# A four-layer attention and feed-forward stack: the order of all steps taken from a table, and filler products left out

**Profile.** How to read it: one execution, slowest core, us unless ns; L and a number is a source line. 1 busy time by engine, 2 the same in 40 slices (tenths; PEclk the granted TensorE clock), 3 DMA queues, 4 the chain that set the end, 5 groups by cost and what they waited for, 6 DMA issues and landing times.

```text
span 1400.8 us, 25935 instructions
## 1 busy us (share of the span) xinstructions
PE 1210.6 (86%) x9020; PEld 842.7 (60%) x9108; DVE 924.0 (66%) x2503; ACT 830.4 (59%) x1562; POOL 546.1 (39%) x1089
## 2 busy tenths in 40 slices
PE   5988989988999989898899987798888988878887
PEld 3666667666777757665576654365554655545554
DVE  2666766664555558867467789967959677785533
ACT  4656555554565436554465655467777686777763
POOL 4222253555443275655443262133332232322224
PEclk8999999999999999999999999999999999999999
DMA  5655422224665442312566562211312012111000
GB/s 165 191 178 172 152 77 61 61 76 128 177 180 155 140 127 86 99 50 65 171 189 194 166 191 80 63 42 46 84 46 68 17 46 68 54 54 45 8 8 16
DMA packets 98351, 140.01 MB, mean 100 GB/s; under 512 B 12336, under 2 KB 79792, under 8 KB 98224
## 3 DMA queue, kind: packets, MB, share of 16 engines
q1 hardware_dynamic: 90192, 105.58, 25.3%
q0 software_dynamic: 8032, 32.78, 8.2%
HBM read 65.43 MB, written 22.54 MB: 63 GB/s over the span
## 4 chain that ended last, share of the span: by engine, by line
PE 39%; DVE 24%; ACT 15%; POOL 10%; issue 9%; DMA 2%; another core or an unknown queue 0%; SPq 0%; DVEq 0%; ACTq 0%; POOLq 0%
PE ps L946 10%; DVE neg_max L1621 4%; PE ps L1166 3%; PE ps L1069 3%; PE ps L938 3%; DVE bn L1505 3%; PE ps L988 3%; PE ps L967 3%; ACT q_st L1394 2%; ACT xn L1336 2%; ACT probs L1382 2%; POOL rstd L1931 2%; PE ps L954 2%; PE ps L1130 2%; PE ps L1173 2%
## 5 line engine op out<-in xcount | busy, mean ns | idle before, releaser
L1382 ACT ACTIVATE probs<-ps 128x384 f32<-128x384 f32 (+1 forms) x512 | 274.2, 542 | 195.4 <-PE ps L991 66.9
L1621 DVE TENSOR_REDUCE neg_max<-ps 128x2 f32<-128x512 f32 x256 | 173.4, 681 | 128.1 <-PE ps L967 68.4
L1618 DVE TENSOR_REDUCE tri<-ps 128x3 f32<-128x384 f32 x256 | 139.8, 550 | 110.8 <-PE ps L970 91.1
L1928 POOL TENSOR_SCALAR var_eps<-mv 128x2 f32<-128x2 f32 (+1 forms) x115 | 27.3, 237 | 473.1 <-DVE mv L1508 457.7
L967 PE MATMUL ps<-k_st,q_st 96*128 96x256 bf16 (+1 forms) x1024 | 184.9, 262 | 24.6 <-DVE neg_max L1621 10.5
L988 PE MATMUL ps<-q_st,k_st 104*128 104x256 bf16 (+1 forms) x1024 | 185.1, 262 | 8.7 <-ACT q_st L1394 4.3
L1394 ACT ACTIVATE q_st<-ps 8x1024 bf16<-8x1024 f32 x128 | 130.2, 1017 | 21.5 <-PE ps L1050 14.6
L1069 PE MATMUL ps<-probs,v 128*32 128x256 f32 (+1 forms) x2048 | 125.3, 362 | 12.7 <-ACT probs L1382 12.3
L967 PEld LDWEIGHTS ps<-k_st,q_st 96*128 96x128 bf16 x1024 | 98.4, 99 | 56.6 <-DVE neg_max L1621 16.5
L988 PEld LDWEIGHTS ps<-q_st,k_st 104*128 104x128 bf16 x1024 | 92.6, 99 | 60.5 <-issue 20.8
L931 PE MATMUL ps<-diag_s,ident_b 128*128 128x512 bf16 x407 | 102.1, 386 | 22.7 <-DVE ring L1832 6.5
(11 more groups left out here) (273 smaller groups left out, 2708.9 us busy)
## 6 DMA issues: line engine op xcount, KB each, us to landing
k_st<-parts SPq DMA_DIRECT2D x192, 128.0 KB
q_st<-parts SPq DMA_DIRECT2D x192, 128.0 KB
x_rows<-wo SPq DMA_DIRECT2D x10, 768.0 KB, 5.6
ctx_t<-in_ctx_t SPq DMA_DIRECT2D x16, 256.0 KB, 3.0
ring<-x_rows SPq DMA_DIRECT2D x31, 128.0 KB
y_rows<-ring SPq DMA_DIRECT2D x31, 128.0 KB
xn_t<-x_rows SPq DMA_DIRECT2D x31, 128.0 KB
y_rows<-vec SPq DMA_DIRECT2D x31, 128.0 KB
```

Of the source, the lines that this page charges most:

```text
L1382: nc.scalar.activation(probs[:, (hg % 2) * HPG + h4, 0:width], tile_of(key)[:, 0:width], ACT.Exp, scale=SCALE).then_inc(*tile_drained(key))
L1618: V.tensor_reduce(tri[:, hg, h4, :], tile_of(key)[:, 0:3 * P].rearrange("p (j t) -> p j t", t=P), AX.X, ALU.max, negate=True).then_inc(*ti ...
L1621: V.tensor_reduce(neg_max[:, hg, h4, :], tile_of(key).rearrange("p (j t) -> p j t", j=SJ), AX.X, ALU.max, negate=True).then_inc(*tile_drai ...
```

**Old kernel.**

- time, median of 3 runs: 1398.17 us (1397.73 to 1398.83)
- span of the profiled execution: 1400.8 us
- instructions: 25,935
- mean granted TensorE clock: 0.981
- HBM traffic over the span: 63 GB/s

**Computes.**

```python
def reference(x, ctx_1024, mask_BxSxS2_ik0, ...):
    ...
    x = x + _L0_xattn_ref(_layernorm(x, axis=-1), ctx_1024, ctx_1024, L0_xattn_Wq, L0_xattn_Wk, L0_xattn_Wv, L0_xattn_bv, L0_xattn_Wo, L0_xattn_bo)
    x = x + _L0_ffn_ref(_layernorm(x, axis=-1), L0_ffn_weight)
    x = x + _L1_xattn_ref(_layernorm(x, axis=-1), ctx_1024, ctx_1024, ...)
    x = x + _L1_ffn_ref(_layernorm(x, axis=-1), L1_ffn_gate_w, L1_ffn_w_gate, L1_ffn_w_up, L1_ffn_w_down, L1_ffn_ws_gate, L1_ffn_ws_up, L1_ffn_ws_down)
    x = x + _L2_xattn_ref(ctx_1024, _layernorm(x, axis=-1), mask_BxSxS2_ik0, ...)
    x = x + _L2_ffn_ref(_layernorm(x, axis=-1), L2_ffn_w_gate, L2_ffn_w_up, L2_ffn_w_down)
    x = x + _L3_xattn_ref(_layernorm(x, axis=-1), ctx_1024, ctx_1024)
    x = x + _L3_ffn_ref(_layernorm(x, axis=-1), L3_ffn_qweights, L3_ffn_scales, L3_ffn_biases, L3_ffn_lora_a, L3_ffn_lora_b, ...)
    return x
```

**Change tried.** The formulas and `IDLE`'s entries go. Each part of a step on one engine now is a step of its own, and the table `AT` gives, for each of 627 lanes of such steps, the time of every step in tenths of a microsecond; the steps of all lanes are issued in the order of these times. The table has 5,092 entries, from 0.9 us to 1129.8 us. By the same reading the old formulas go from -48.0 us (the first norm) to 1241.2 us (the last store). The times only order the instructions and choose PSUM banks; nothing waits for a time. Semaphore waits that the old order made needless are added, above all for the two halves of `probs` and of `o_raw`. The `IDLE` products were full 128x512 products of bf16. The arithmetic that is used, its engines, its shapes and its transfers stay.

```diff
-TIME = (32.0, 42.0)
-LEAD = (7, 7)
-SECOND_AT = 16 * TIME[0] + 9.0
-START = {item: n * TIME[0] if n < 2 * B else SECOND_AT + (n - 2 * B) * TIME[1] for item, n in SLOT.items()}
-TILE_AT = [START[1, (g + 1) * NB - 1] + TIME[0] + 42.0 for g in range(GROUPS)]
-TILE_STEP = (3.5, 2.8)
-MERGE_AT, MERGE_STEP = [TILE_AT[g] + GT * TILE_STEP[g] + 12.0 for g in range(GROUPS)], (8.5, 8.5)
-LOW_AT = MERGE_AT[1] + 10.0
-LORA_AT = max(LOW_AT, START[2, 2] + TIME[1] + 2.0) + 2.0
-ROUND_AT = (START[1, B - 1] - 20.0, START[1, B - 1] + TIME[0] + 14.0)
...
+def two_groups_before(L, b, hg):
+
+    if hg > 1:
+        return L, b, hg - 2
+    n = SLOT[L, b] - 1
+    return (*ORDER[n], hg + 2) if n >= 0 else None
...
-IDLE = {
-    "turn_max": {(0, 0, 3): 2, (1, 5, 2): 20, (1, 6, 3): 8, (1, 7, 2): 5, (2, 5, 0): 3, (2, 6, 0): 3,
-        (2, 7, 0): 3, (3, 5, 0): 5},
...
-def heads(part, half):
-
-    order = HALVES[half]
-    T, lead = TIME[half], LEAD[half]
-    for u in range(-lead, len(order) * H):
-        t = START[order[0]] + u * T / H
-        yield t
-        if u >= 0:
-            part.score(*order[u // H], u % H)
-        if u + lead < len(order) * H:
-            part.maxima(*order[(u + lead) // H], (u + lead) % H)
-        yield t + 0.6
-        if u >= 0:
-            part.exp(*order[u // H], u % H)
-        if u + lead < len(order) * H:
-            part.reduce(*order[(u + lead) // H], (u + lead) % H)
+AT = (
+    (336, 339, 347, 352, 375, 389, 398, 401, 427, 443, 454, 459, 482, 496, 501, 509, 521, 535, 537, 548, 562, 593, 607, 609,
...
+DRAIN = 6
+
+IDLE = {}
...
+def scores(part):
+    for L, b in ORDER:
+        for h in range(H):
+            yield
+            part.score(L, b, h)
+
+
+def exponents(part):
+    for L, b in ORDER:
+        for h in range(H):
+            yield
+            part.exp(L, b, h)
+
...
-def norm(part, p, b, t):
-
-    wait = (3.4, 5.8, 6.8) if p[1] in "01" else (5.0, 6.6, 7.6)
-    yield t
+def norm(part, p, b):
+    yield
     part.ln(p, b)
-    yield t + wait[0]
+    yield
+    part.ln_power(p, b)
+    yield
     part.apply(p, b)
-    yield t + wait[1]
+    yield
     part.turn(p, b)
-    yield t + wait[2]
+    yield
     part.turned(p, b)
 
...
-    due = {n: (next(lane), n) for n, lane in enumerate(lanes)}
-    while due:
-        t, n = min(due.values())
-        clock[0] = t
-        later = next(lanes[n], None)
-        if later is None:
-            del due[n]
-        else:
-            due[n] = (max(t, later), n)
...
+def program(part, clock):
+
+    lanes = lanes_of(part)
+    for lane in lanes:
+        next(lane)
+    for t, n in sorted((t, n) for n, times in enumerate(AT) for t in times):
+        clock[0] = t / 10
+        next(lanes[n], None)
 
...
-            if use == "c" and min(map(free_at, among))[0] > clock[0]:
+            if use == "c" and min(map(free_at, among))[0] > clock[0] and all(free_at(n)[0] <= clock[0] for n in lent):
                 among += banks["m"]
             bank = bank_of[key] = min(among, key=free_at)
+            lent.discard(bank)
+            if use == "c" and bank in banks["m"]:
+                lent.add(bank)
             if bank in held_by:
                 pe.wait_ge(*drained[bank].at(held_by[bank]))
             held_by[bank] = key
             drained[bank].step(key)
+            for _ in range(IDLE.get(key, 0)):
+                nc.tensor.matmul(ps[:, bank, :], ident_b[:, :], diag_s[:, :, :, :].rearrange("p l j t -> p (l j t)"), start=True,
+                                 stop=True, skip_group_check=True)
             return ps[:, bank, :]
...
+                    before = two_groups_before(L, b, hg)
+                    if h4 == 0 and before:
+                        act.wait_ge(*pv_done.at(before))
...
```

More of the change, by code:

```diff
@@ new lines, with row_maxima, reductions @@
+DRAIN = 6
[10 more added lines that the diff above has]
+            part.exp(L, b, h)
+def row_maxima(part):
+    for L, b in ORDER:
+        for h in range(H):
+            yield
+            part.maxima(L, b, h)
+def reductions(part):
+    for L, b in ORDER:
+        for h in range(H):
+            yield
+            part.reduce(L, b, h)
@@ L179, in head_group @@
     part.output(L, b, hg)
-    yield t + 6.4
+    yield
     part.normalise(L, b, hg)
 def keys(part, L, b):
-    j = START[L, b] - (time_of(L) if (L, b) != (0, 0) else 1.5 * time_of(L))
-    yield j + 0.6
+    yield
     part.k_out(L, b)
-    yield j + 2.8
+    yield
     part.k_hi(L, b)
-    yield j + 2.0
+    yield
     part.k_rest(L, b)
+    yield
+    part.k_low(L, b)
+    yield
+    part.k_stack(L, b)
 def stacks(part, L, b):
-    j = START[L, b] - time_of(L)
-    yield j + 5.0
+    yield
@@ L199, in stacks, with values_first @@
     part.q_out(L, b)
-    yield j + 6.4
+    yield
     part.q_hi(L, b)
-    yield j + 8.0
+    yield
     part.q_rest(L, b)
-    yield j + 8.2
+    yield
+    part.q_low(L, b)
+    yield
+    part.q_stack(L, b)
+def values_first(part, L, b):
+    yield
     part.v_out(L, b)
-    yield j + 11.8
+    yield
     part.v_take(L, b)
-def norm(part, p, b, t):
-    wait = (3.4, 5.8, 6.8) if p[1] in "01" else (5.0, 6.6, 7.6)
-    yield t
+def norm(part, p, b):
+    yield
     part.ln(p, b)
-    yield t + wait[0]
+    yield
+    part.ln_power(p, b)
+    yield
@@ L216, in norm, with add_bias @@
     part.apply(p, b)
-    yield t + wait[1]
+    yield
     part.turn(p, b)
-    yield t + wait[2]
+    yield
     part.turned(p, b)
[L223 to L233, removed]
+def add_bias(part, L, b):
+    yield
+    part.add_bias(L, b)
 def before_first(part, b):
-    j = START[0, b]
     if b > 2:
-        yield j - 3 * TIME[0]
+        yield
         part.load(0, b)
-    yield from norm(part, "l0a", b, j - 1.5 * TIME[0])
+    yield from norm(part, "l0a", b)
@@ L243, in before_first @@
     yield from stacks(part, 0, b)
 def project(part, L, b):
-    t = START[L, b] + time_of(L) + 6.2
-    wait = (1.0, 6.6, 5.0) if L < 2 else (1.4, 3.2, 2.0)
-    yield t
+    yield
     part.project_in(L, b)
-    yield t + wait[0]
+    yield
     part.projected(L, b)
-    yield t + wait[1]
+    yield
     part.project_out(L, b)
-    yield t + wait[2]
+    yield
     part.project_add(L, b)
 def between_first(part, b):
-    t = START[0, b] + TIME[0] + OUT[0]
     yield from project(part, 0, b)
-    yield from norm(part, "l0f", b, t)
@@ L264, in between_first @@
-    yield t + NORM[0]
+    yield from norm(part, "l0f", b)
+    yield
     part.ffn0(b)
-    yield t + NORM[0] + 0.8
+    yield
     part.ffn0_add(b)
-    yield from norm(part, "l1a", b, t + NORM[0] + 3.2)
+    yield from norm(part, "l1a", b)
     yield from stacks(part, 1, b)
 def after_first(part, b):
-    t = START[1, b] + TIME[0] + OUT[0]
     yield from project(part, 1, b)
-    yield from norm(part, "l1f", b, t)
-    t += NORM[0]
-    yield t
+    yield from norm(part, "l1f", b)
+    yield
@@ L279, in after_first @@
     part.logits(b)
-    yield t + 1.6
+    yield
     part.route(b)
-    yield t + 3.4
+    yield
+    part.route_exp(b)
+    yield
     part.weigh(b)
-    yield t + 5.6
+    yield
     part.count(b)
-    yield t + 6.6
+    yield
     part.seen(b)
-    yield t + 7.4
+    yield
     part.allot(b)
-    yield t + 9.4
+    yield
     part.rows_begin(b)
-    yield t + 11.4
+    yield
     part.rows_at(b)
-    yield t + 13.4
+    yield
+    part.allotted(b)
+    yield
     part.place(b)
-    yield t + 13.8
@@ L297, in after_first @@
-    part.allotted(b)
-    yield t + 16.0
+    yield
     part.scatter(b)
 def shared_experts(part, b):
[L304 to L317, removed]
+    for e in range(E, ES):
+        yield
+        part.up(e, b)
+        yield
+        part.shared_tanh(e, b)
+        yield
+        part.shared_mult(e, b)
@@ L318, in shared_experts, with fills, routed @@
+    yield
     part.shared_down(b)
-    yield s + 9.6
+    yield
     part.shared_add(b)
-def routed(part):
+def fills(part):
     for n in range(12):
-        yield 24.0 + 9.0 * n
+        yield
         part.fill(n)
[L328 to L332, removed]
-def tile(part, i):
[L337 to L341, removed]
+def routed(part, g):
+    yield
+    part.tile_experts(g)
+    yield
+    part.assign(g)
+    yield
+    part.assigned(g)
@@ L342, in tile, with tile_weights @@
+def tile_weights(part, i):
+    yield
+    part.gather(i)
+def tile(part, i):
+    yield
+    part.tile_load(i)
+    yield
     part.tile_turn(i)
-    yield t + 6.8
+    yield
     part.tile_turned(i)
-    yield t + 7.6
+    yield
     part.tile_up(i)
-    yield t + 9.2
+    yield
     part.tile_tanh(i)
-    yield t + 9.8
+    yield
     part.tile_mult(i)
-    yield t + 11.4
+    yield
     part.tile_down(i)
-    yield t + 12.4
+    yield
     part.tile_out(i)
-    yield t + 13.0
+    yield
     part.tile_store(i)
@@ L359, in merge @@
 def merge(part, b):
-    g, n = divmod(b, NB)
-    t = MERGE_AT[g] + n * MERGE_STEP[g]
-    yield t
+    yield
     part.fetch(b)
-    yield t + 6.0
+    yield
     part.merge(b)
 def early(part):
```

(317 more changed lines are left out.)

201 lines of the change are left out of this document (98 added, 103 removed), and 750 rows, old and new, of the table AT.

**Estimate beforehand.** TensorE was taken to bound the kernel, though not at its limit (busy 1210.6 of 1400.8 us). The table's 1129.8 us times 1.085 gives 1226 us, plus a little for the clock: 1235 us, between 1155 and 1350 us.

**Outcome.** Run time went down by 10.8%.

The changed kernel takes 1245.62 us (median of 4 runs, 1244.47 to 1251.56) against 1398.5 us before: a ratio of 0.8918, with a 95% interval of 0.8895 to 0.8941. It takes 10.8% less time.

What follows compares the result with a forecast made beforehand.

Steps and rivals of the forecast that it cites:

- 292 us lie open to a better order: Whole kernel, TensorE: 190 us idle and 102 us of filler, 292 us in all, lie open to a better order.
- the second term: TensorE's busy time: 102.1 us are products that nobody reads, counted as open to a better order.
- The 1108 us of useful products: TensorE's busy time of 1210.6 us without 102.1 us of unread products: about 1108 us are of use.
- The parts on single engines can move by themselves: Engine queues: each engine's part moves by itself, so late VectorE or DMA results hold up no unrelated products; no separate size.
- The table's 1129.8 us, times the 1.085: Whole kernel: the new table's end at 1129.8 us, times the old plan's factor of 1.085 (1289 to 1398), gives 1226 us.
- the allowance of 9 us for the clock: Whole kernel: a little added to 1226 us, giving 1235 us, for a clock granted at 0.95 to 0.97 in some windows.
- The other form of the same sum: Whole kernel: 1226 us put otherwise, as 1108 us of useful TensorE products plus about 120 us of idle time.
- The clock might fall without the fillers: TensorE's clock: fillers kept it up in waits; a mean of 0.92 instead of 0.98 stretches 1108 us by some 70 us.
- The strongest way to be slower: Whole kernel: tight order stalls as often, 292 us stay open, clock falls to 0.92: about 1470 us; chance of slower 0.12.

**Why the prediction was right, and which of its steps missed.**

The main cause of the gain is the order in which each engine's queue holds the work, and not the removal of the unused products. Without fillers on either side, the old order takes 1454.7 us and the new one 1245.6 us, 209 us less; the measured gain is smaller, 153 us, since the fillers saved 54 us in the old order. With the changed kernel's code, the old order took 1469.2 us (one run), the new order with the cut-off parts joined again 1307.7 us, and the new order with these parts in places of their own 1245.6 us. Of the spans' difference without fillers (1452.8 - 1242.7 = 210.1 us), 132.7 us are TensorE's idle time (258.8 to 126.1 us), and 77.4 us are that the same products run faster (1194.0 to 1116.6 us), where the clock stands at half for 66 us and not for 242 us. (Records of 54 products are missing from the trace of the old order without fillers, so the split is good to a few us.) Two lines of waits show the kind of it, in the old order without fillers and then in the new (who waits for what: us in total, times, longest us):

```profile
PE ps L954 <- ACT xn L1336: 33.0, 20, 5.1
PE ps L1069 <- ACT probs L1382: 30.8, 15, 3.9
```

```profile
PE ps L1709 <- ACT xn L2085: 8.2, 4, 3.1
PE ps L1826 <- ACT probs L2134: 2.9, 5, 1.0
```

These are the transposes that wait for a norm, and the products with V that wait for the exponentials. TensorE stands idle in these waits, with the rest of its queue behind the product that waits. In the new order other work stands in front of such a product, and the two lines fall from 63.8 to 11.1 us.

Point by point:

- **292 us lie open to a better order, 190 us of idle TensorE time and 102 us of unused products.** The sum came out, but the second term was misread. Taken away alone, the unused products made the kernel 53.6 us slower (1401.05 to 1454.66 us): the time at half clock rose from 52 us to 242 us, and the useful products took some 60 to 85 us more. They were not open time. They paid for themselves, as long as the order left gaps. Put back into the new order, they cost 70 us (1315.4 against 1245.6 us). The 1108 us of useful products behind the first sum were also a low count, by up to some 24 us: in the new order the same subtraction leaves 1092.6 us for products that take 1116.6 us alone.
- **The parts on single engines can move by themselves, so that a late result holds up less.** Right. With the new order kept and the cut-off parts joined again, the kernel took 1307.7 us: the division is worth 62 us of the gain. The earlier load of the expert tiles' rows is about 20 us of them (1265.6 us with this load alone put back); the rest comes with the parts joined besides it, most of them GpSimd's, though TensorE's own queue was the same in all three kernels.
- **The table's 1129.8 us, times the 1.085 by which the old plan was missed, gives 1226 us; and a little more for the clock.** The factor was 1.103 (1245.6 / 1129.8), too low by 1.6%, a small miss; the allowance of 9 us for the clock covered half of it. That it came so near is in part luck. The 1.085 was taken from a kernel whose fillers saved 54 us. Without fillers, as in the changed kernel, the old plan of 1289.2 us took 1454.7 us, a factor of 1.128, and that would have given 1275 us. The new plan was kept better than the old one, for which the prediction gave no reason. The other form of the same sum, 1108 us of useful products and 120 us of idle time, met 1116.6 and 126.1 us, but it is no second check, as the 120 us were what the first form left.
- **The clock might fall without the fillers.** The mechanism is real, as the old order without them showed (mean granted clock 0.917 against 0.981 in the kernel before), but in the new order it cost little: 0.973. The windows of 100 us that the allowance was read from are no measure of it: in the kernel before, the clock stood at 1.00 from 1200 to 1300 us with TensorE busy for 79.5 us. TensorE was busy with useful work for 90% of the span, against 82% in the old order without fillers.
- **The strongest way to be slower: the new order stalls as often as the old, the clock falls to 0.92, some 1470 us.** Its price was near and its condition wasn't met. The old order without fillers took 1454.7 us at a mean clock of 0.917, and the new code run in the old order 1469.2 us at 0.914. The new order halved the idle time instead (258.8 to 126.1 us).

On the clock, the Trainium skill says, on its page "TensorE: Matmul & The Clock Gate" (Part 1: The HAM clock gate), that a monitor sets the array's clock by how busy TensorE has been of late, 1.2 GHz when it idles and 2.4 GHz when it is busy. These traces agree in the main: half clock for 242 us where TensorE idled for 258.8 us, for 52 us where fillers stood in its gaps, and for 66 us where the order left fewer gaps. The sum of idle time alone doesn't tell it: 190.2 us of it went with the 52 us before, and 126.1 us with the 66 us after.

What stays open: which moves in the new order carry most of it. The code around the order gains nothing in the old order (1469.2 us), and the new places by stretches of 20 us, with the old order within, gain nothing either (1653.3 us, one run), though that list is nearer to the old order than to the new one. No run took apart the moves of TensorE, VectorE and ScalarE.

**What to carry to other kernels.**

Count filler products as a payment for the clock, not as free time: try the kernel without them, in the same order, before their time is added to what a new order may win, and try again after each change of order, since the sign can turn (here the fillers took 54 us off the old order's time and added 70 us to the new one's). When a step has parts on several engines, give each part a place of its own in its queue: loads that stand some 6 us earlier in the plan were worth 20 us. A sum of busy and idle time tells how much is open, but only a run with one term taken away tells what that term is worth; and what is left after the busy time of some products is taken from the whole is a low count, where records overlap.

**What was not expected of the hardware.**

With the 446 filler products, some 102 us of TensorE time by the 407 of them on record, the clock stood at half for 190 us less (52 against 242 us), and the other products were some 60 to 85 us shorter. A mixed order, in which a TensorE step stands 1.4 places in the mean from the old order's and 3.5 from the new one's, took 1653.3 us in its one run, with TensorE idle for 390 us of the span. With TensorE's queue unchanged, joined parts on the other engines cost 62 us. The time of this kernel hangs on a few places in its queues.
